# Ranks of a scan kept in PSUM and selected piece by piece, and the edge norm multiplied in by ScalarE, in a graph network of four layers

## The edit

In the gather stage each scan writes its ranks over the counts in PSUM instead of to SBUF. A one-column copy carries the last rank to the next piece, in a small tile `carry`, and each piece is selected by a COPY_PREDICATED of its own over 403 columns, with the ranks read from PSUM. TensorE waits for that selection before it writes the bank again.

The multiplication of the gathered rows by the edge norm goes from VectorE (one instruction for a group of 8 tiles) to ScalarE (eight instructions, one for each tile, with the norm as a scale for each partition). VectorE then waits for ScalarE before it splits the rows. The two large ScalarE functions of this stage (Exp, Sin), which ScalarE ran when their inputs came, now stand at fixed places of its loop. Two pairs of semaphores are merged to make room. The branch for unordered edges is changed likewise and doesn't run with these inputs.

```diff
@@ -295,6 +295,7 @@
 
         red = sb("red", [P, 2, QUAD, SPAN])
         hi_hot = sb("hi_hot", [P, 2, QUAD, SLOTS], BF16)
+        carry = sb("carry", [P, 2])
 
         ps = ctx.enter_context(nc.psum_tensor("ps", [P, 8 * BANK], F32))
 
@@ -327,7 +328,8 @@
         s_dve = sem("s_dve")
         s_cosarg = sem("s_cosarg")
         s_cos = sem("s_cos")
-        s_b0in, s_b0, s_flagin, s_flagp, s_flag = [sem(n) for n in ("s_b0in", "s_b0", "s_flagin", "s_flagp", "s_flag")]
+        s_b0in, s_b0, s_flag = [sem(n) for n in ("s_b0in", "s_b0", "s_flag")]
+        s_flagin, s_flagp, FLAG_FROM = s_b0in, s_b0, 2
         s_tot = [sem(f"s_tot{o}") for o in range(2)]
         s_pre = [sem(f"s_pre{o}") for o in range(2)]
         s_nt = [sem(f"s_nt{o}") for o in range(2)]
@@ -348,6 +350,7 @@
         s_chot, s_cnt, s_ctot, s_cend = [sem(n) for n in ("s_chot", "s_cnt", "s_ctot", "s_cend")]
         s_hit2, s_step2, s_scan2, s_plan2 = [sem(n) for n in ("s_hit2", "s_step2", "s_scan2", "s_plan2")]
         s_fields = sem("s_fields")
+        s_rown, s_cpy2 = sem("s_rown"), sem("s_cpy2")
         s_go, s_rowc, s_padw, s_ohd, s_msg = [
             sem(n) for n in ("s_go", "s_rowc", "s_padw", "s_ohd", "s_msg")]
         s_roww = [sem(f"s_roww{i}") for i in range(2)]
@@ -450,6 +453,8 @@
 
         assert max(COUNT_AT) < GROUPS_IN - 6 and max(CELL_AT) < PLAN_AT
         MAX_AT = 12
+        COS_AT = max(COUNT_AT) + 1 + 21 // 3
+        assert COS_AT < GROUPS_IN
         NORM_AT = 7
         FIELDS_LAG, TABLES_LAG, ROWS_LAG = 10, 13, 16
 
@@ -1098,10 +1103,10 @@
                         pe.wait_ge(s_const, N_FIRST)
                     first_buckets(B0_AT.index(c))
                 if c == FLAG_AT:
-                    pe.wait_ge(s_flagin, 1)
+                    pe.wait_ge(s_flagin, FLAG_FROM + 1)
                     pe.matmul(bank(0, 1), ones[:, :], faults[:, 0:1], start=True, stop=True).then_inc(s_flagp, 1)
                 if c == FORM_AT:
-                    pe.wait_ge(s_flagin, 2)
+                    pe.wait_ge(s_flagin, FLAG_FROM + 2)
                     pe.matmul(bank(1, 2), ones[:, :], faults[:, 0:6:5], start=True, stop=True).then_inc(s_flagp, 1)
             pe.wait_ge(s_const, N_CONSTS)
             pe.wait_ge(s_set, 4)
@@ -1137,7 +1142,7 @@
                 b, i = divmod(c, 4)
                 pe.wait_ge(s_hit2, b + 1)
                 if c >= 2:
-                    pe.wait_ge(s_scan2, c - 1)
+                    pe.wait_ge(s_cpy2, c - 1)
                 t0, skip = i * ICH, 1 if i == 0 else 0
                 pe.matmul(bank(5 + i % 2, ICH), before_b[:, :], hit[:, b % 2, t0:t0 + ICH], start=True, stop=False)
                 pe.matmul(bank(5 + i % 2, ICH - skip, at=skip), from_b[:, :],
@@ -1167,6 +1172,8 @@
                 if between:
                     between(0)
                 pe.wait_ge(s_gat[gg % RING], 16 * GROUP * (gg // RING + 1))
+                if gg < GROUPS_IN:
+                    pe.wait_ge(s_rown, gg + 1)
                 for i in range(2):
                     pe.wait_ge(s_w, 2 * gg + i + 1)
                     for j in range(QUAD):
@@ -1514,10 +1521,18 @@
                 act.wait_ge(s_sq, served[0])
                 act.activation(ap, ap, ACT.Exp if name == "exp" else ACT.Sqrt, bias=zeros_c[:, 0:1]).then_inc(s_sr, 1)
 
-            act.wait_ge(s_exq, 1)
-            act.activation(ex_t, ex_t, ACT.Exp, bias=zeros_c[:, 0:1]).then_inc(s_ext, 1)
-            act.wait_ge(s_cosarg, 1)
-            act.activation(cw, cw, ACT.Sin, bias=halfpi[:, 0:1], scale=-float(np.pi) / CUTOFF).then_inc(s_cos, 1)
+            for g in range(GROUPS_IN):
+                act.wait_ge(s_gat[g % RING], 16 * GROUP * (g // RING + 1))
+                for j in range(GROUP):
+                    t, row = g * GROUP + j, ring[:, g % RING, j, 0:FEAT]
+                    scaled = act.activation(row, row, ACT.Copy, scale=meta_b[:, t, M_NORM:M_NORM + 1])
+                scaled.then_inc(s_rown, 1)
+                if g == MAX_AT + 4:
+                    act.wait_ge(s_exq, 1)
+                    act.activation(ex_t, ex_t, ACT.Exp, bias=zeros_c[:, 0:1]).then_inc(s_ext, 1)
+                if g == COS_AT:
+                    act.wait_ge(s_cosarg, 1)
+                    act.activation(cw, cw, ACT.Sin, bias=halfpi[:, 0:1], scale=-float(np.pi) / CUTOFF).then_inc(s_cos, 1)
 
             def gates(q, near):
 
@@ -1778,10 +1793,10 @@
                 dve.tensor_reduce(faults[:, 5:6], small[:, 6, 0:3], AX_X, ALU.add).then_inc(s_flagin, 1)
                 yield
                 yield from column_steps()
-                dve.wait_ge(s_flagp, 1)
+                dve.wait_ge(s_flagp, FLAG_FROM + 1)
                 dve.tensor_scalar(flag[:, :], bank(0, 1), 0.5, None, ALU.is_gt).then_inc(s_flag, 1)
                 yield
-                dve.wait_ge(s_flagp, 2)
+                dve.wait_ge(s_flagp, FLAG_FROM + 2)
                 link(dve.tensor_reduce(small[:, 6, 3:4], bank(1, 2), AX_X, ALU.add))
                 link(dve.tensor_scalar(form[:, 0:1], small[:, 6, 3:4], 0.5, None, ALU.is_gt))
                 dve.tensor_scalar(form[:, 1:2], small[:, 6, 3:4], 0.5, None, ALU.is_le).then_inc(s_flag, 1)
@@ -2080,15 +2095,17 @@
             def cell_piece(c):
                 b, i = divmod(c, 4)
                 dve.wait_ge(s_step2, c + 1)
-                if i >= 1:
-                    dve.wait_ge(s_scan2, c)
                 t0 = i * ICH
-                dve.tensor_tensor_scan(count[:, t0:t0 + ICH], bank(5 + i % 2, ICH), zeros_b[:, 0:ICH],
-                                       count[:, t0 - 1:t0] if i else 0.0,
+                ranks = bank(5 + i % 2, ICH)
+                dve.tensor_tensor_scan(ranks, ranks, zeros_b[:, 0:ICH], carry[:, (c - 1) % 2:(c - 1) % 2 + 1] if i else 0.0,
                                        ALU.add, ALU.add).then_inc(s_scan2, 1)
+                dve.wait_ge(s_scan2, c + 1)
+                if i < 3:
+                    link(dve.tensor_copy(carry[:, c % 2:c % 2 + 1], ranks[:, ICH - 1:ICH]))
+                dve.copy_predicated(scratch[:, t0:t0 + ICH], hit[:, b % 2, t0:t0 + ICH].bitcast(U16), ranks) \
+                    .then_inc(s_cpy2, 1)
                 if i == 3:
-                    dve.wait_ge(s_scan2, c + 1)
-                    link(dve.copy_predicated(scratch, hit[:, b % 2, :].bitcast(U16), count))
+                    dve.wait_ge(s_cpy2, c + 1)
                     if b + 2 < N_BUCKETS:
                         mark_cells(b + 2)
 
@@ -2166,13 +2183,17 @@
                     dve.wait_ge(s_used, q - 1)
                 for j in range(QUAD):
                     t = q * QUAD + j
-                    last = dve.tensor_scalar(W[:, q % 2, j, :], iota[:, :], meta_b[:, t, M_LO:M_LO + 1],
-                                             meta_b[:, t, M_NORM:M_NORM + 1], ALU.is_equal, ALU.mult)
+                    if q < 2 * GROUPS_IN:
+                        last = dve.tensor_scalar(W[:, q % 2, j, :], iota[:, :], meta_b[:, t, M_LO:M_LO + 1], None,
+                                                 ALU.is_equal)
+                    else:
+                        last = dve.tensor_scalar(W[:, q % 2, j, :], iota[:, :], meta_b[:, t, M_LO:M_LO + 1],
+                                                 meta_b[:, t, M_NORM:M_NORM + 1], ALU.is_equal, ALU.mult)
                 last.then_inc(s_w, 1)
 
             def edge_group(g):
 
-                for _ in range(3):
+                for _ in range(2):
                     link(dve.memset(lo_2[:, 0, 0:1], 0.0))
                 edge_weights(2 * g)
                 edge_weights(2 * g + 1)
@@ -2203,8 +2224,7 @@
                 rest, low = parts_w[:, g % 2, 0, 0:n, :], parts_w[:, g % 2, 1, 0:n, :]
                 if g == 0:
                     place_hots(0)
-                dve.wait_ge(s_gat[g % RING], 16 * GROUP * (g // RING + 1))
-                link(dve.tensor_tensor(rows, rows, meta_b[:, t:t + n, M_NORM][:, :, None].to_broadcast([P, n, FEAT]), ALU.mult))
+                dve.wait_ge(s_rown, g + 1)
                 if g >= 2:
                     dve.wait_ge(s_used, 2 * (g - 1))
                 link(dve.tensor_tensor(rest, rows, ring_h[:, g % RING, 0:n, :], ALU.subtract))
```

## The computation

```python
# layer 0: the one whose messages the gather stage of the kernel sums up
h1 = relu(einsum('ni,rij->nrj', x, weight1) + bias1)
h2 = einsum('nrj,rjo->nro', h1, weight2)
msg = h2[src, edge_type] * norm                 # norm: (edges, 1)
x = layernorm(x + relu(segment_sum(msg, dst, 6250) + bias2))
# layer 1: softmax of norm over the edges of a dst node
ex = exp(norm - segment_max(norm, dst)[dst])
x = layernorm(x + elu(segment_sum(x[src] * (ex / segment_sum(ex, dst)[dst])[:, None], dst)))
# layer 2: two steps with both directions' degrees; layer 3: gate from edge_attr, emb, a cosine of the distance
```

## Baseline

| what | us |
|---|---|
| time, median of 3 runs | 5959.18 |
| lowest, highest | 5956.63, 5967.72 |
| span of the profiled execution | 5940.3 |
| GpSimd busy | 4132.7 (70%) |
| VectorE busy | 4197.8 (71%) |
| TensorE matmul busy | 3808.1 (64%) |
| ScalarE busy | 2341.0 (39%) |
| first gather starts, last gather starts | 202.68, 2341.03 |

### Its profile

One profiled execution on the slowest core, in us unless ns is written; L12 is line 12 of the kernel. 1 busy time (PEld: TensorE's weight loads), 2 busy tenths in 40 slices (PEclk: granted clock), 3 DMA queues, 4 the chain that ended last, 5 costly groups with the idle time before them and its releaser, 6 DMA issues.

```text
span 5940.3 us, 125925 instructions
## 1 busy us (share of the span) xinstructions
PE 3808.1 (64%) x48224; PEld 2970.5 (50%) x48225; DVE 4197.8 (71%) x9427; ACT 2341.0 (39%) x3778; POOL 4132.7 (70%) x3857
## 2 busy tenths in 40 slices
PE   8355555555555553477777777777776588767764
PEld 7355554333333332255555555555554477666664
DVE  5555555666666666277787777777876966689998
ACT  2000000000000000366666666666665567777774
POOL 3677777777777776777777777777777312377774
PEclk7555555555555555555656556556555599978886
DMA  4666322222222221254444444544444266688885
GB/s 166 200 198 205 102 60 57 63 56 56 56 55 55 57 56 39 47 91 95 94 92 90 96 93 93 91 94 93 94 93 87 64 181 186 181 210 208 208 208 124
DMA packets 1414692, 652.72 MB, mean 110 GB/s; under 512 B 1069539, under 2 KB 1283823, under 8 KB 1413953
## 3 DMA queue, kind: packets, MB, share of 16 engines
q1 hardware_dynamic: 1309185, 533.53, 37.6%
q0 software_dynamic: 104896, 110.96, 8.6%
HBM read 475.32 MB, written 168.79 MB: 108 GB/s over the span
## 4 chain that ended last, share of the span: by engine, by line
POOL 50%; issue 17%; DVE 12%; PE 8%; DMA 7%; ACT 3%; SPq 3%; DVEq 0%; POOLq 0%; ACTq 0%
POOL ring L912 26%; POOL by_src L923 23%; DVE meta_b L2580 4%; DMA meta_b<-blocks 3%; PE ps L1481 2%; PE ps L1376 2%; ACT meta_b L1656 1%; PE ps L1078 1%; DVE dst_i L2590 1%; DMA by_src<-meta_a,row_src 1%; DVE meta_b L2708 1%; DMA meta_a<-in_attrT 1%; DMA ring<-h_table,meta_b 1%; DVE ring L2714 1%; SPq L784 1%
## 5 line engine op out<-in xcount | busy, mean ns | idle before, releaser
L923 POOL DMA_INDIRECT by_src<-meta_a,row_src x1612 | 1740.1, 1079 | 519.0 <-issue 482.0
L912 POOL DMA_INDIRECT ring<-h_table,meta_b x1616 | 1682.6, 1041 | 533.2 <-issue 487.6
L1244 PE MATMUL ps<-ring,WX 128*128 128x48 bf16 x2188 | 416.1, 237 | 960.7 <-DVE row_src L2211 960.6
L1244 PEld LDWEIGHTS ps<-ring,WX 128*128 128x128 bf16 x2188 | 364.6, 167 | 982.3 <-DVE row_src L2211 982.2
L1520 ACT ACTIVATE until_sorted<-until_sorted,halfpi 128x1612 f32<-128x1612 f32 x1 | 1.6, 1637 | 1972.2 <-DVE until_sorted L1910 1972.2
L1282 PE MATMUL ps<-meta_a,w1T 40*48 40x256 f32 x806 | 406.5, 603 | 475.2 <-DMA meta_a<-in_attrT 314.2
L1596 ACT ACTIVATE rb<-rb,place_c 128x1152 int16<-128x1152 int16 x478 | 596.2, 1247 | 157.8 <-DMA rb<-dst_rows 156.6
L1376 PE MATMUL ps<-WX,meta_b 128*128 128x49 bf16 (+1 forms) x14742 | 621.2, 205 | 15.3 <-ACT meta_b L1606 11.5
L1376 PEld LDWEIGHTS ps<-WX,meta_b 128*128 128x128 bf16 x14742 | 595.2, 111 | 24.9 <-ACT meta_b L1606 12.3
L1606 ACT ACTIVATE meta_b<-rb,ones 128x1152 bf16<-128x1152 int16 x478 | 598.9, 1253 | 19.9 <-PE ps L1376 0.4
L2580 DVE TENSOR_TENSOR meta_b<-big,meta_a 128x1152 bf16<-128x1152 bf16 x546 | 540.6, 990 | 0.0
(11 more groups left out here) (338 smaller groups left out, 8481.1 us busy)
## 6 DMA issues: line engine op xcount, KB each, us to landing
rb<-src_rows SPq DMA_DIRECT2D x273, 288.0 KB
rb<-dst_rows SPq DMA_DIRECT2D x273, 288.0 KB
meta_b<-blocks SPq DMA_DIRECT2D x490, 144.0 KB, 2.5
by_src<-default SPq DMA_DIRECT2D x44, 1456.0 KB
meta_a<-by_src SPq DMA_DIRECT2D x273, 216.0 KB, 3.5
rb<-lo_rows SPq DMA_DIRECT2D x202, 256.0 KB
blocks<-at_table SPq DMA_DIRECT2D x229, 144.0 KB
meta_a<-in_attrT SPq DMA_DIRECT2D x402, 80.0 KB
```

What stands on the lines that cost most here:

```text
L912: pool.indirect_dma_start(ring[:, gg % RING, j, 0:width], None, table, bass.IndirectOffsetOnAxis(ap=index(g * GROUP + j), axis=0)) \
L923: pool.indirect_dma_start(by_src, bass.IndirectOffsetOnAxis(ap=row_src[:, t:t + 1], axis=0), rec[:, q % RECS, j, :], None).then_inc(s_sc[q ...
L1244: mm = pe.matmul(acc_of(FROM[T] + h, FEAT), hot_w[:, g % 2, h, :, j], rows, start=False, stop=False, skip_group_check=True)
```

## Timing with the edit

The edit saved 1.6% of the run time.

The changed kernel takes 5868.12 us (median, 5863.12 to 5872.27) against 5957.91 us (5947.46 to 5967.72) for the kernel before: ratio 0.9843, 95% interval 0.9827 to 0.9859, so 84 to 103 us less. In a second series, where the kernel before took 5937.23 us, the ratio was 0.9893 (0.9878 to 0.9908), 55 to 72 us less. The profiled span went from 5940.3 to 5865.8 us, by 74.5 us. The execution profiled before was faster than every timed one of the first series (5947.46 us was the fastest).

The account below looks back on a forecast made before the run. The prediction took GpSimd issuing row gathers one after another to bound the gather stage. Selection 55 us plus norm 18 us minus 1 us for ScalarE's tail made 72 us less: 5887 us, range 5855 to 5920.

Parts of the forecast that it names:

- The limit: Gather stage, about 203 to 2343 us: GpSimd issuing row gathers serially is the bound; VectorE counts only by stretching gathers.
- The main cause: Gather stage: 49 COPY_PREDICATED of 1.94 us hold gathers by 64 us; four pieces with PSUM source save 55 us.
- The norm: Gather stage: taking the norm multiply (0.57 us, 202 times) from VectorE gives up to 25 us; 18 us taken.
- ScalarE and the tail: Gather stage: ScalarE's eight scalings ready rows 1 us later; behind the last gather 0.37 us becomes 1.6 us.
- the ring of four groups: Gather stage: the ring hides ScalarE's 1 us later rows everywhere except behind the last gather.
- The strongest way to the other side: Gather stage: PSUM pieces well over 0.5 us hold gathers, shifted operations add 0.4 us in 202 groups: 5980 us; slower 0.03.
- The sum: Whole kernel: 55 + 18 - 1 = 72 us less, so 5887 us.

## Afterwards

### Why the prediction was right, and where its sizes were off

**The limit.** The prediction said that in the gather stage GpSimd's issuing of gathers, one each 1.25 us, sets the time, and that VectorE matters only by the gathers it holds off, that is, makes longer because they begin while one of its instructions runs. This held. With one more whole selection for each bucket, the kernel before became 46 to 64 us slower, although VectorE was busy for only 199 of 300 us in that stage. And in the changed kernel the pieces and rank copies keep VectorE busier than the one selection did (119.2 + 23.1 us against 95.9), and it is still faster.

**The main cause.** The whole selection, a COPY_PREDICATED of 1.94 us with ranks and mask both in SBUF, held off the one gather that began under it: in the trace before 49 gathers by 62.9 us in all, in the trace after 7 by 2.1 us under its pieces. The prediction had 64 us for these holds and expected 55 us of them to go. With this part of the change alone, the kernel took 5883.37 us against 5932.27 us, 41 to 61 us less; the 55 us lie in that. What stayed was not where the prediction looked for it, under the pieces: another 8.3 us of holds appeared under two tensor_scalar instructions behind the last piece of a bucket, under which no gather had begun before. Two things work together. Short pieces do most: four pieces selected from SBUF instead of PSUM still gained 40 to 56 us. The source in PSUM gives the rest: on one chip 5875.42 us against 5886.79 us, with the last gather 10.5 us earlier, and among the first three pieces of the buckets none of 37 gathers beginning under one was held, against 34 of 48 with the source in SBUF.

The Trainium skill, in "SBUF — State Buffer", section "Who interferes with whom", says that a VectorE instruction with two SBUF inputs contends with a GpSimd instruction that reads SBUF, through a shared read interface, and that one with at most one SBUF input, outside the 2-port modes, doesn't. The traces agree on both for the first three pieces: 0.95 us for the gather beginning 0.12 us into a piece with its ranks in PSUM, 1.28 us for one beginning 0.12 us into a piece with its ranks in SBUF. The last of a bucket's four pieces is an exception: with its ranks in PSUM it still held 7 of 17 gathers.

**The norm.** The prediction gave the move of the norm's multiply to ScalarE 18 us, on the assumption that the operations behind it only move. This term was too large. With this part alone the kernel took 5929.82 us against 5932.27 us, 0 to 11 us less. Two things were wrong in its size. The multiply held gathers by 19.3 us in the one trace that the prediction had; in the two other traces with the multiply in place, with the new selection and with the whole selection twice, it was 12.5 and 11.4 us. And the two subtractions behind it didn't only move: without the multiply they held 15.2 to 20.7 us in five traces, with it 10.7 to 15.8 us in three. Taken together, multiply and subtractions held 31.9, 23.1 and 27.2 us with the multiply on VectorE, and 15.2 to 20.7 us without, about 9 us less in the mean.

**ScalarE and the tail.** Eight small operations take 1.92 us, where 1.6 was forecast. Behind the last gather they replace a multiply of 0.37 us. Behind the others the ring of four groups hid them, as said: between the first and the last gather GpSimd waited for others by only 1 us in all, beyond the fixed 0.3 us between two.

**The strongest way to the other side** was that pieces from PSUM take well over 0.5 us and hold gathers too, and that the moved operations cost 0.4 us in each group, 80 us. Pieces took 0.61 us and held almost nothing, and the subtractions cost 4 us more in all.

**The sum.** 72 us were forecast, and 84 to 103 us were measured in one series, 55 to 72 us in another, with 74.5 us between the two profiled spans. The forecast lies between the series, so that it came near is in part luck: its norm term was too large, and the two series lie 30 us apart. Why the kernel before took 5947 to 5968 us in one series and 5932 to 5940 us in the other, and the changed one 5863 to 5872 and 5865 to 5883, no trace here shows; against the one trace of the kernel before, whose span of 5940.3 us is near those of the second series, both traces of the changed one give 66 to 68 us up to the last gather, and for what the first series shows beyond that no cause was found.

### What to carry to other kernels

Where GpSimd's queue of indirect DMAs is the limit, look in the timeline for the VectorE instruction under each long one. In this kernel a long instruction with two SBUF inputs cost about its remaining time at the next start, and cutting it to well below the distance of two starts, or giving it one input in PSUM, took most of that away. For an instruction shorter than the distance of two starts, an estimate of the most it can cost is the chance that a start falls under it times half its length: 29 us for 196 pieces of 0.61 us here, and 12 to 17 us were measured with their ranks in SBUF, where 49 of 1.94 us had 63. Taking the multiply off VectorE was worth less than its own holds, since the instructions behind it then met more starts. And the same multiply held gathers by 19.3, 12.5 and 11.4 us in the traces of three kernels that contain it, so a term of that size shouldn't be taken from one trace.

### What was not expected

The fourth piece of a bucket holds gathers even with its ranks in PSUM (7 of 17 starts, 9 of 16, 11 of 17 in three traces), while none of 118 starts under the first three was held. What differs is that a tensor_scalar over SBUF follows it at once in VectorE's queue, where the others are followed by a scan that reads PSUM or, after a pause, by other work, and that no copy of the last rank stands ahead of it. Which of these is the cause was not tried.

VectorE pays too, but only at a gather's very start. Two multiplies of the kernel before, each with the gather that began under it:

```profile
934.03 0.63 DVE L2207 TENSOR_TENSOR ring<-ring,meta_b 128x384 f32<-128x384 f32 x1 [3.58 <-DMA ring<-h_table,meta_b]
934.07 0.94 POOL L912 DMA_INDIRECT ring<-h_table,meta_b  x1 [0.30 <-issue]
...
1398.17 0.56 DVE L2207 TENSOR_TENSOR ring<-ring,meta_b 128x384 f32<-128x384 f32 x1 [1.98 <-DMA ring<-h_table,meta_b]
1398.22 1.33 POOL L912 DMA_INDIRECT ring<-h_table,meta_b  x1 [0.30 <-issue]
```

In this trace all 46 multiplies that began less than 0.045 us before a gather took 0.59 to 0.63 us instead of 0.56, and their gathers 0.95 us at most. All 46 that began 0.047 to 0.133 us before one took 0.56 us at most, and their gathers 1.25 to 1.33 us. The pieces with their ranks in SBUF did likewise (up to 0.69 us instead of 0.61), those with their ranks in PSUM did not. The Trainium skill, "SBUF — State Buffer", section "Who interferes with whom", says that the order of issue, not the shape of an operation, decides which of the two waits. The traces agree as far as a gather waits for the VectorE instruction under which it begins. They differ at the first 0.045 us, where the multiply began first and was the one that took longer, and there the measurement decides. A gather that was already under way didn't lengthen VectorE's instructions: in the same trace 390 of the 402 subtractions of 384 columns began during a gather, and all of them took 0.56 us.
